# Spreading the routing weights of a mixture of experts over the partitions from SBUF instead of from a DRAM copy

## Chip, cores and metric

One Trainium2 chip, all 8 cores. Each core computes one of 8 sequences by itself, with the same program. The time is that of the slowest core on the device, in microseconds (us), as the median of several runs.

## What is computed

A layer with a state space mixer, and after it a layer with a mixture of experts. Only the second concerns the change:

```
h      = layernorm(x)                                  # 512 tokens x 256
probs  = softmax(h @ router_w.T)                       # 512 x 16 experts
comb   = the 4 largest of probs per token, divided by their sum, 0 elsewhere
routed = sum over e of comb[:, e] * ((silu(h @ w_gate[e]) * (h @ w_up[e])) @ w_down[e])
shared = silu(h @ sh_gate) * (h @ sh_up) @ sh_down
x      = x + layernorm(routed + sigmoid(h @ sh_gate_w) * shared)
```

Every expert is computed for all tokens, and `comb` weights the hidden layer. An expert has 176 hidden units.

## The kernel before, in words

The hidden units stand on the partitions, the 512 tokens along the free dimension. The hidden units of the shared expert fill 6 chunks (the last one half), and the 16 x 176 = 2816 hidden units of the experts, laid one behind the other, fill 22 chunks of 128 (`ROUTED_CHUNKS`). A chunk's partitions therefore belong to one or two experts. `expert_rows(r)` at L266 says which: for routed chunk r it gives one or two pairs of a range of partitions and an expert.

For each routed chunk TensorE computes gate and up in `up` (L1204; each product is three float32r matmuls of 128x512, L997 to L999, from values split in a high and a low part), and two steps later the down projection in `down` (L1235; matmuls of 128x256, L1247 to L1249). Between them `hidden` on VectorE (L908) multiplies the gate, after SiLU by ScalarE (L559), with the combination weights (L915) and then with the up product (L918); ScalarE (L569) and VectorE (L930) split the result for the down projection. Banks are used by turns of two: the gate matmuls of step s wait for `hidden_done` of step s - 2.

The weights that L915 needs are the tile `spread[r % 3]`, 128 partitions x 512 tokens: on each partition the row of `comb_t` (16 experts x 512 tokens, SBUF, written by VectorE at L896) of the expert that this hidden unit belongs to. The tiles are filled by DMA, since a row has to get onto other partitions. There are 3 of them (`SPREAD_SLOTS`), each with a semaphore of its own, `spread_loaded0` to `spread_loaded2`.

All these DMAs are issued by SP, in an order written out by hand (L310 to L321). SP waits for `comb_t_done`, stores `comb_t` in the DRAM tensor `comb_scratch`, waits until the store has landed, and then goes through the 22 routed chunks: from the fourth on it waits until L915 of the chunk three before is done (`weighted_done`), then issues the one or two parts of the spread, and one load of expert weights (`load_raw`, L294, 384 KB, which has its own wait for a free slot) as long as there are any left, which is for the first 19 chunks. Weight loads and spreads thus lie on the same queue. The 9 weight loads before them were issued earlier.

```
sp.wait_ge(sem("comb_t_done"), 1)
sp.dma_start(comb_dram, comb_t[:]).then_inc(sem("comb_stored"), 16)
sp.wait_ge(sem("comb_stored"), 16)
```

SP has one more DMA in which both sides lie in SBUF: L307 copies partitions 64 to 127 of `bc_act` to each half of the partitions of `c_act`, 128 KB each time, at about 24 us.

Of the kernel before, what the change touches and what calls it, by code (L numbers as in the profile page):

```python
# [7 lines left out]
SEQ, D_MODEL = 512, 256  # L8
# [3 lines left out]
EXPERTS, TOP_K, I_MOE, I_SHARED = 16, 4, 176, 704  # L12
# [24 lines left out]
RAW_SLOTS, W_SLOTS, H_SLOTS, SPREAD_SLOTS = 3, 6, 3, 3  # L37
# [26 lines left out]
def w_cols(c):  # L64

    return slice(0, U_OFF) if c == SHARED_CHUNKS - 1 else slice(0, W_COLS)
# [25 lines left out]
def sandwich_kernel(nc, x, w_in, w_out, small_d, gates_w, moe_w, ident_d, causal_d, later_d, index_d, out):  # L92
    F32, F32R, U32 = mybir.dt.float32, mybir.dt.float32r, mybir.dt.uint32
# [5 lines left out]
    def sem(name):  # L99
        if name not in sems:  # L100
            sems[name] = whole.enter_context(nc.semaphore(name))
        return sems[name]
# [8 lines left out]
    def alloc(name, shape, dt=F32):  # L111
        return whole.enter_context(nc.sbuf_tensor(name, shape, dt))
# [8 lines left out]
    def tokens(q):  # L121
        return slice(q * P, (q + 1) * P)
# [7 lines left out]
    def steps_of(i):  # L130
        return slice(i * PAIR, (i + 1) * PAIR)
# [3 lines left out]
        return slice(h // 2 * STATE, (h // 2 + 1) * STATE)  # L135

    with whole:
        comb_dram = nc.dram_tensor("comb_scratch", (EXPERTS, SEQ), F32, kind="Internal").ap()


        ident = alloc("ident", [P, P])
        causal = alloc("causal", [P, P])
        later = alloc("later", [P, P])
# [69 lines left out]
        comb_t = alloc("comb_t", [EXPERTS, SEQ])  # L213
# [14 lines left out]
        spread = [alloc(f"spread{i}", [P, SEQ]) for i in range(SPREAD_SLOTS)]  # L228
# [37 lines left out]
        def expert_rows(r):  # L266

            first = r * P // I_MOE
            cut = min((first + 1) * I_MOE - r * P, P)
            parts = [(slice(0, cut), first)]  # L270
            return parts + ([(slice(cut, P), first + 1)] if cut < P else [])
# [7 lines left out]
        with nc.Block() as block:  # L279
            @block.sync  # L280
            def _(sp):
                w_in_v = w_in.rearrange("(k p) n -> p k n", p=P)
                x_v = x.rearrange("(q p) d -> p q d", p=P)

                for i in range(2):
                    sp.dma_start(x_in[:, steps_of(i), :], x_v[:, steps_of(i), :]).then_inc(sem(f"x_loaded{i}"), 16)
                for i, cols in enumerate(W_IN_PARTS):
                    sp.dma_start(win_raw[:, :, cols], w_in_v[:, :, cols]).then_inc(sem(f"win_loaded{i}"), 16)
                sp.dma_start(causal[:], causal_d).then_inc(sem("causal_loaded"), 16)
                sp.dma_start(w_o[:], w_out.rearrange("(h p) n -> p h n", p=P)).then_inc(sem("wo_loaded"), 16)  # L290
                sp.dma_start(rw_raw[:], gates_w.rearrange("(k p) e -> p k e", p=P)).then_inc(sem("rw_loaded"), 16)
                sp.dma_start(index[:], index_d).then_inc(sem("index_loaded"), 16)

                def load_raw(c):  # L294

                    if c >= RAW_SLOTS:
                        sp.wait_ge(sem("w_lo_done"), c - RAW_SLOTS + 1)
                    sp.dma_start(raw[c % RAW_SLOTS][:, w_cols(c)], moe_w[c, :, w_cols(c)]).then_inc(sem(f"raw_loaded{c % RAW_SLOTS}"), 16)


                sp.wait_ge(sem("win_lo_done"), len(W_IN_PARTS))
                for c in range(RAW_SLOTS):
                    load_raw(c)

                sp.wait_ge(sem("silu_bc_done"), 1)
                for half in range(2):
                    sp.dma_start(c_act[half * STATE:(half + 1) * STATE, :], bc_act[STATE:P, :]).then_inc(sem(f"c_copied{half}"), 16)  # L307
                for c in range(RAW_SLOTS, W_SLOTS + RAW_SLOTS):
                    load_raw(c)
                sp.wait_ge(sem("comb_t_done"), 1)  # L310
                sp.dma_start(comb_dram, comb_t[:]).then_inc(sem("comb_stored"), 16)
                sp.wait_ge(sem("comb_stored"), 16)
                for r in range(ROUTED_CHUNKS):
                    if r >= SPREAD_SLOTS:

                        sp.wait_ge(sem("weighted_done"), r - SPREAD_SLOTS + 1)
                    for rows, e in expert_rows(r):
                        sp.dma_start(spread[r % SPREAD_SLOTS][rows, :], comb_dram[e:e + 1, :].to_broadcast(
                            [rows.stop - rows.start, SEQ])).then_inc(sem(f"spread_loaded{r % SPREAD_SLOTS}"), 16)
                    if W_SLOTS + RAW_SLOTS + r < CHUNKS:  # L320
                        load_raw(W_SLOTS + RAW_SLOTS + r)  # L321
                for q in range(QS):
                    sp.wait_ge(sem(f"final_done{q}"), 1)
                    sp.dma_start(out[tokens(q), :], final[:, q, :]).then_inc(sem("out_stored"), 16)
                sp.wait_ge(sem("out_stored"), 16 * QS)
# [1030 lines left out]
```

## Time and profile before

| | us |
|---|---|
| median of 3 runs | 190.28 (190.26 to 190.38) |
| the profiled execution's own time | 190.22 |
| its span on the slowest core, core 3 | 188.4 |
| spans of the 8 cores | 183.7 to 188.4 |
| TensorE busy | 173.4 (92% of the span) |
| VectorE, ScalarE, GpSimd busy | 110.2, 86.4, 82.9 |
| read from DRAM | 19.12 MB |

The span runs from the first to the last instruction of a core; the time also holds what lies around it. Engines are named PE (TensorE), PEld (its weight loads), DVE (VectorE), ACT (ScalarE), POOL (GpSimd) and SP; SPq is the issue of a DMA by SP. The busy time of TensorE counts matmuls that overlap once. The DMA share is the mean busy share of the core's 16 DMA engines, from which nothing follows yet of the bytes that they moved; those are in the line GB/s. Some names of tiles in the profile are those of the memory: `win_hi`, `win_lo` and `win_raw` are also the slots of the expert weights, `seg_hi` and `seg_lo` the split hidden values, and `bank` any PSUM bank.

### The profile page before, as it was taken

The page shows a single profiled execution, that of the slowest core. Times are in us where ns is not written, and L with a number is a line of the kernel's source. Part 1 is how long each engine was busy: PE and PEld are TensorE (multiplying, and loading weights), DVE is VectorE, ACT ScalarE, POOL GpSimd, SP SyncE. Part 2 cuts the span into 40 slices and gives each one's busy share as a digit, 9 for nine tenths or more (in the row PEclk, how much of TensorE's full clock was granted, in tenths as well). Part 3 has the DMA queues.
Part 4 walks back from the last instruction along what each step waited for, and adds up shares of the span by engine and source line. Part 5 has one row for each costly group of instructions (what it writes and reads, how often), then busy time and mean ns, then how long its engine had stood idle before and what let it go on. Part 6 is the DMA issues. An engine that isn't in the chain of part 4 may idle for free.

```text
span 188.4 us, 2853 instructions; the slowest of 8 cores (183.7 to 188.4 us)
## 1 busy us (share of the span) xinstructions
PE 173.4 (92%) x1012; PEld 147.7 (78%) x1012; DVE 110.2 (59%) x249; ACT 86.4 (46%) x151; POOL 82.9 (44%) x73
## 2 busy tenths in 40 slices
PE   5589999998999999999399999999999999999970
PEld 4275878796789989987288888888888888888870
DVE  0775896787867648950575465445554554445564
ACT  3144869961843544470344554454444544442222
POOL 2455299756749400191064444444433334450002
PEclk9957999999999999999759999999999999999998
DMA  4860720000422320008995757695545676320003
GB/s 114 204 208 12 239 56 0 5 0 18 147 64 83 96 76 0 2 10 58 230 296 166 150 174 187 140 175 140 155 140 147 175 176 160 99 60 3 0 0 111
DMA packets 11359, 20.14 MB, mean 107 GB/s; under 512 B 1856, under 2 KB 4544, under 8 KB 11344
## 3 DMA queue, kind: packets, MB, share of 16 engines
q1 hardware_dynamic: 10912, 19.80, 41.2%
q10 hardware_dynamic: 432, 0.15, 0.4%
q8 instruction: 8, 0.13, 0.3%
q14 instruction: 7, 0.06, 0.1%
HBM read 19.12 MB, written 0.56 MB: 104 GB/s over the span
## 4 chain that ended last, share of the span: by engine, by line
PE 82%; DMA 9%; DVE 3%; POOL 1%; issue 1%; SPq 1%; ACT 1%; POOLq 1%; DVEq 0%
PE bank L997 17%; PE bank L998 16%; PE bank L999 16%; PE bank L1247 7%; PE bank L1248 7%; PE bank L1249 6%; DMA spread<-comb_scratch 4%; PE bank L1160 4%; DMA win_raw<-in_W_in 4%; PE bank L1100 2%; DMA comb_scratch<-comb_t 1%; PE bank L1115 1%; PE bank L1143 1%; PE bank L1042 1%; PE bank L1095 1%
## 5 line engine op out<-in xcount | busy, mean ns | idle before, releaser
L370 POOL TENSOR_TENSOR w_lo<-win_raw,w_hi 128x768 fp32r<-128x768 f32 x15 | 27.9, 1865 | 36.8 <-ACT w_hi L508 36.2
L569 ACT ACTIVATE seg_hi<-bank 128x512 fp32r<-128x512 f32 (+2 forms) x34 | 17.8, 523 | 50.8 <-DVE bank L918 50.8
L370 POOL TENSOR_TENSOR win_lo<-win_raw,win_hi 128x768 fp32r<-128x768 f32 (+1 forms) x13 | 23.4, 1800 | 28.8 <-ACT win_hi L508 28.2
L915 DVE TENSOR_TENSOR weighted<-bank,spread 128x512 f32<-128x512 f32 x22 | 15.2, 691 | 31.2 <-ACT bank L559 24.1
L997 PE MATMUL bank<-xt_hi,win_hi 128*128 128x512 f32 (+2 forms) x82 | 31.1, 379 | 0.2 <-POOL win_lo L343 0.2
L998 PE MATMUL bank<-xt_lo,win_hi 128*128 128x512 f32 (+2 forms) x82 | 30.7, 374 | 0.0
L997 PE MATMUL bank<-xt_hi,w_hi 128*128 128x512 f32 (+1 forms) x72 | 27.1, 377 | 3.8 <-DVE bank L918 3.4
L999 PE MATMUL bank<-xt_hi,win_lo 128*128 128x512 f32 (+2 forms) x82 | 30.6, 373 | 0.0
L930 DVE TENSOR_TENSOR seg_lo<-bank,seg_hi 128x512 fp32r<-128x512 f32 (+2 forms) x34 | 20.3, 596 | 17.1 <-ACT seg_hi L569 17.0
L999 PE MATMUL bank<-xt_hi,w_lo 128*128 128x512 f32 (+1 forms) x72 | 26.6, 370 | 0.0
L998 PE MATMUL bank<-xt_lo,w_hi 128*128 128x512 f32 (+1 forms) x72 | 26.6, 369 | 0.0
L918 DVE TENSOR_TENSOR bank<-weighted,bank 128x512 f32<-128x512 f32 (+2 forms) x34 | 20.5, 602 | 6.6 <-PE bank L999 5.6
L559 ACT ACTIVATE bank<-bank 128x512 f32<-128x512 f32 x22 | 12.8, 583 | 14.2 <-PE bank L999 14.2
L997 PEld LDWEIGHTS bank<-xt_hi,w_hi 128*128 128x128 f32 x72 | 14.1, 196 | 6.0 <-issue 4.1
L997 PEld LDWEIGHTS bank<-xt_hi,win_hi 128*128 128x128 f32 (+1 forms) x82 | 15.9, 194 | 3.2 <-issue 1.1
L999 PEld LDWEIGHTS bank<-xt_hi,win_lo 128*128 128x128 f32 (+1 forms) x82 | 15.8, 193 | 3.1 <-issue 0.6
L998 PEld LDWEIGHTS bank<-xt_lo,win_hi 128*128 128x128 f32 (+1 forms) x82 | 15.9, 194 | 2.3 <-issue 0.3
L1247 PE MATMUL bank<-w_hi,seg_hi 128*128 128x256 f32 x60 | 17.1, 285 | 0.0
L1248 PE MATMUL bank<-w_lo,seg_hi 128*128 128x256 f32 x60 | 17.0, 283 | 0.0
L1249 PE MATMUL bank<-w_hi,seg_lo 128*128 128x256 f32 x60 | 16.9, 282 | 0.0
L999 PEld LDWEIGHTS bank<-xt_hi,w_lo 128*128 128x128 f32 x72 | 14.1, 196 | 2.3
L998 PEld LDWEIGHTS bank<-xt_lo,w_hi 128*128 128x128 f32 x72 | 14.1, 196 | 1.7
(171 smaller groups left out, 332.2 us busy)
## 6 DMA issues: line engine op xcount, KB each, us to landing
win_raw<-in_moe SPq DMA_DIRECT2D x27, 384.0 KB, 3.8
spread<-comb_scratch SPq DMA_DIRECT2D x8, 256.0 KB, 4.6
spread<-comb_scratch SPq DMA_DIRECT2D x4, 224.0 KB, 4.0
spread<-comb_scratch SPq DMA_DIRECT2D x4, 192.0 KB, 4.6
spread<-comb_scratch SPq DMA_DIRECT2D x4, 160.0 KB, 3.6
x_in<-in_x SPq DMA_DIRECT2D x2, 256.0 KB, 4.5
win_raw<-in_W_in SPq DMA_DIRECT2D x2, 256.0 KB, 7.4
win_raw<-in_W_in SPq DMA_DIRECT2D x1, 512.0 KB, 9.2
```

The lines of the kernel that those rows point to most:

```text
L370: nc.gpsimd.tensor_tensor(w_lo[slot_of(c)][:, w_cols(c)], raw[c % RAW_SLOTS][:, w_cols(c)], f32(w_hi[slot_of(c)][:, w_cols(c)]), ALU.subtr ...
L559: nc.scalar.activation(p_g[b][:], p_g[b][:], ACT.Silu).then_inc(sem("silu_g_done"), 1)
L569: nc.scalar.activation(h_hi[s % H_SLOTS][rows, cols], hidden_bank(s)[rows, cols], ACT.Copy).then_inc(sem("h_hi_done"), 1)
L915: nc.vector.tensor_tensor(weighted[b][:], p_g[b][:], spread[r % SPREAD_SLOTS][:], ALU.mult).then_inc(sem("weighted_done"), 1)
L918: nc.vector.tensor_tensor(hidden_bank(s)[rows, cols], weighted[b][rows, cols], hidden_bank(s)[rows, cols], ALU.mult).then_inc(sem("hidden_ ...
L930: nc.vector.tensor_tensor(h_lo[s % H_SLOTS][rows, cols], hidden_bank(s)[rows, cols], f32(h_hi[s % H_SLOTS][rows, cols]), ALU.subtract).the ...
L997: nc.tensor.matmul(dst, lh, rh, start=start, stop=False)
L998: nc.tensor.matmul(dst, lh, rl, start=False, stop=False)
L999: return nc.tensor.matmul(dst, ll, rh, start=False, stop=stop)
L1247: nc.tensor.matmul(dst, hh[:, tokens(q)], hi, start=(s == (0, EARLY)[q // PAIR] and q % PAIR == 0), stop=False, skip_group_check=True)
L1248: nc.tensor.matmul(dst, hh[:, tokens(q)], lo, start=False, stop=False, skip_group_check=True)
L1249: last = nc.tensor.matmul(dst, hl[:, tokens(q)], hi, start=False, stop=(s in (EARLY - 1, FIRST_ROUTED - 1, len(STEPS) - 1)), skip_group_ch ...
```

## The change

The DRAM tensor, the store into it and the wait for the store are gone. The spreads read `comb_t` directly: the source of each part is row e of `comb_t`, that is one partition, with a second dimension of step 0 that repeats it for each partition of the destination.

```diff
     with whole:
-        comb_dram = nc.dram_tensor("comb_scratch", (EXPERTS, SEQ), F32, kind="Internal").ap()
...
                 sp.wait_ge(sem("comb_t_done"), 1)
-                sp.dma_start(comb_dram, comb_t[:]).then_inc(sem("comb_stored"), 16)
-                sp.wait_ge(sem("comb_stored"), 16)
                 for r in range(ROUTED_CHUNKS):
                     if r >= SPREAD_SLOTS:
 
                         sp.wait_ge(sem("weighted_done"), r - SPREAD_SLOTS + 1)
                     for rows, e in expert_rows(r):
-                        sp.dma_start(spread[r % SPREAD_SLOTS][rows, :], comb_dram[e:e + 1, :].to_broadcast(
-                            [rows.stop - rows.start, SEQ])).then_inc(sem(f"spread_loaded{r % SPREAD_SLOTS}"), 16)
+                        sp.dma_start(spread[r % SPREAD_SLOTS][rows, :], comb_t[e:e + 1, :].unsqueeze(1).to_broadcast(
+                            [1, rows.stop - rows.start, SEQ])).then_inc(sem(f"spread_loaded{r % SPREAD_SLOTS}"), 16)
                     if W_SLOTS + RAW_SLOTS + r < CHUNKS:
                         load_raw(W_SLOTS + RAW_SLOTS + r)
```

## Rows read from the trace of the kernel before

**Rows 1.** The page, core 3: span, busy us, and granted clock in 40 equal slices.

```profile
span 188.4 us, 2853 instructions; the slowest of 8 cores (183.7 to 188.4 us)
...
PE 173.4 (92%) x1012; PEld 147.7 (78%) x1012; DVE 110.2 (59%) x249; ACT 86.4 (46%) x151; POOL 82.9 (44%) x73
...
PEclk9957999999999999999759999999999999999998
```

**Rows 2.** Chain of waits around the change: start us, us, what.

```profile
80.64 0.69 DVE comb_t L896
81.34 2.21 DMA comb_scratch<-comb_t
83.57 7.47 DMA spread<-comb_scratch
91.14 0.70 DVE weighted L915
91.86 0.71 DVE bank L918
...
93.47 0.43 PE bank L998
...
100.07 0.23 PE bank L998
```

**Rows 3.** Waits from 80 to 185 us: total us, times, longest.

```profile
DVE weighted L915 <- ACT bank L559: 24.1, 20, 1.3
...
DVE weighted L915 <- DMA spread<-comb_scratch: 7.2, 1, 7.2
...
PE bank L997 <- DVE bank L918: 3.4, 1, 3.4
```

**Rows 4.** Windows of core 3: busy us by engine, clock, DMA share, GB/s.

```profile
83.60:91.10 7.50, 5.72 (x31) 4.48 (x29) 0.39 (x1) 0.49 (x1) 1.82 (x1) 1.00 0.70 75
92.60:98.20 5.60, 5.50 (x14) 4.37 (x15) 3.75 (x7) 3.64 (x6) 2.55 (x2) 0.50 1.03 292
105.00:125.00 20.00, 20.00 (x117) 17.50 (x117) 10.29 (x17) 8.71 (x14) 9.25 (x5) 1.00 0.70 155
```

**Rows 5.** Instructions on the tile spread: ns min/median/max, first and last start.

```profile
L318 SPq DMA_DIRECT2D spread<-comb_scratch x36: 313/428/2750, 83.6 to 165.8; - x36
L915 DVE TENSOR_TENSOR weighted<-bank,spread x22: 680/692/693, 91.1 to 177.7; 128x512 f32<-128x512 f32 x22
```

**Rows 6.** DMA issues of the whole span: count, KB each, median us to landing.

```profile
win_raw<-in_moe SPq DMA_DIRECT2D x27, 384.0 KB, 3.8
spread<-comb_scratch SPq DMA_DIRECT2D x8, 256.0 KB, 4.6
...
spread<-comb_scratch SPq DMA_DIRECT2D x4, 32.0 KB, 3.9
```

**Rows 7.** DMA queues from 22 to 30 us in 40 slices, and an issue.

```profile
DMA  7542111000000299589800000000000000000000
GB/s 307 230 169 108 77 46 46 15 0 0 0 0 0 61 225 215 143 226 225 195 21 0 0 0 0 0 0 0 0 0 0 0 0 0 0 0 0 0 0 0
...
23.58 1.16 SPq L307 DMA_DIRECT2D c_act<-bc_act  x2
```

**Rows 8.** DMA queues from 150 to 160 us, in 40 slices of 0.25 us.

```profile
GB/s 184 258 209 270 381 381 356 168 86 107 66 25 8 0 0 0 111 98 221 319 381 356 258 229 266 78 74 74 25 49 74 8 0 111 37 111 246 393 418 336
```

**Rows 9.** Timeline of the end: start us, us, instruction.

```profile
177.72 0.69 DVE L915 TENSOR_TENSOR weighted<-bank,spread 128x512 f32<-128x512 f32 x1 [1.30 <-ACT bank L559]
...
179.94 0.69 DVE L930 TENSOR_TENSOR seg_lo<-bank,seg_hi 128x512 fp32r<-128x512 f32 x1 [0.66 <-ACT seg_hi L569]
...
182.45 0.28 PE L1249 MATMUL bank<-win_hi,seg_lo 128*128 128x256 f32 x1
```

**Rows 10.** Core 0: a wait of TensorE, and a window.

```profile
PE bank L997 <- DVE bank L918: 1.8, 1, 1.8
...
88.00:100.00 12.00, 10.18 (x58) 8.57 (x57) 7.11 (x12) 5.05 (x9) 3.71 (x2) 1.00 0.67 194
```

## The prediction

> **What bounds the kernel now.** I read the page first: TensorE is busy 92% of the span and the granted clock stays at the upper level but for a few slices [rows 1]. So the span is TensorE's own work plus the stretches where it waits. The chain of waits around the change shows the one stretch of that kind in the second half [rows 2]: `comb_t` is written at 80.64, its copy to DRAM takes 2.21 us to land, the first row of weights that the vector engine needs comes another 7.47 us after its issue, and only then do the products at L915 and L918 free the bank that the next gate matmul waits for. The waits say the same from the other side: VectorE stood 7.2 us for the spread, TensorE 3.4 us for VectorE [rows 3]. Of TensorE's clock the windows show 1.00 up to 91.1, half of it (1.2 instead of 2.4 GHz) after the idle stretch, and 1.00 again later [rows 4]; the matmul steps of 0.43 us instead of 0.23 in the chain are that lower level. From there on every routed chunk takes 4.12 us: the 22 instructions of L915 start from 91.1 to 177.7, so (177.7 - 91.1) / 21 [rows 5]. In that stretch a spread is never waited for again: the 7.2 us are a single wait, the other waits of L915 are ScalarE's [rows 3].
>
> **What the change removes.** One DMA issue and one wait on SP: 83.57 - 81.34 = 2.23 us between `comb_t` ready and the first spread issued [rows 2]. Nothing else is on SP's queue in that time, and behind the wait stood all spreads and all 19 weight loads of the stage. Taken alone this pulls the first product forward by 2.23 us, of TensorE's 3.4 us idle time, and may save the clock's fall as well. Nothing is added in count: 36 spread issues before and after, the same 22 x 128 rows of 2 KB, 22 x 262,144 B = 5.77 MB, in the same order between the same 19 weight loads of 384 KB (7.47 MB) [rows 6]. The issue of a spread costs SP 0.43 us in the middle [rows 5], and I leave that as it is.
>
> **What the change moves.** The source of these 5.77 MB. Each part of a spread reads one row of 2 KB 16 to 128 times; before, from DRAM, now from a single partition of SBUF. This is the open price, since no DMA of the trace reads one partition. The bounds: at best such a read is no slower than from DRAM, where a whole spread lands in 4.6 us beside the weight loads [rows 6]. At worst it goes by the number of partitions. The copy of 64 partitions to `c_act` is the only traffic from SBUF to SBUF, and its 0.2 us slices reach 226 GB/s with the engines up to 90% busy [rows 7]; the same engines reach 418 GB/s where 128 partitions are loaded [rows 8]. Half the partitions, about half the rate. If that went on in proportion, one partition would give 226 / 64 = 3.5 GB/s, and 5.77 MB would take 1,600 us. Between these I take the width of one engine's path, 418 / 16 = 26.1 GB/s, because a path of the memory must be at least as wide as what one DMA engine moves through it, and because the half rate says that the side of SBUF touched, not the count of engines, sets the rate there. All 16 engines then queue for the one row. A spread of 128 rows takes 262,144 B / 26.1 GB/s = 10.0 us, against the 4.12 us that TensorE needs for a chunk, and the 22 of them 221.0 us.
>
> The Trainium skill has this rule (SBUF — State Buffer, "Door 1: The DMA port swizzle"): partitions reach the DMA fabric through 16 ports of about 27.2 GB/s, and a transfer touching partitions 0 to 3 alone was measured at 27.6 GB/s. By that rule 64 partitions on one side are 8 ports, 218 GB/s, and the trace's 226 agrees; the 22 spreads would take 5.77 MB / 27.2 GB/s = 212 us, and the sum below would be 311.
>
> **The sum.** All on the queue of DMA, which is then the bound. It starts when `comb_t` is ready, 81.3 [rows 2]. First bytes come 1.0 us after an issue (`c_act`: issued at 23.6, first traffic in the slice at 24.6 [rows 7]). The spreads take 221.0 us. The 19 weight loads lie on the same rings between them: at 418 GB/s 17.9 us if they stood wholly in line, nothing if an engine does its share while the others keep the row busy; an engine that is done with its share of a spread goes on at once, so I take a quarter, 4.5 us. Then the tail: after the last spread L915, L918, ScalarE's L569 and L930 take 2.9 us with their gaps (177.72 to 180.63); the last down step is 12 matmuls of 0.12 us, 1.4 us, or 2.5 at the lower clock, say 2.0; from its end at 182.7 to the span's end are 5.7 us [rows 9]. That makes 10.6. Span: 81.3 + 1.0 + 221.0 + 4.5 + 10.6 = 318.4. The profiled execution took 190.22 us with a span of 188.4, so 1.8 us lie around it; it stands 0.06 us below the median of the runs, which I leave out. Forecast **320 us**.
>
> What is hidden: TensorE's work per chunk. It is 4.12 us at the full clock and, its steps going from 0.23 to 0.43 us [rows 2], 7.7 at the lower one, both under 10.0. So the lower clock, which its 6 us pauses will bring, costs only in the tail. The weight loads and splits run ahead of need, and the removed 2.23 us only shift the start. Also hidden: the first wait, 7.47 us before, grows to about 10, but that is the first of the 22 spreads in the sum.
>
> **Rivals.**
> *One partition reads as fast as DRAM* (faster). For it: all 16 engines can be given rows, since every part has a multiple of 16 rows (32 KB to 256 KB in steps of 32) [rows 6], and the first spread from DRAM was slow itself, 75 GB/s in the mean of its stretch [rows 4]. Then 2.23 us come off TensorE's 3.4 us of idle time, leaving 1.15 us. Core 0 waited 1.8 us there, and its clock stayed at 1.00 [rows 10]; so the fall on core 3 would likely go too: its 5.6 us at half speed [rows 4] do what 2.8 us do at the full one. 190.2 - 2.2 - 2.8 = **185.2**. It decides at the rate at which spread and weights fit in a chunk: 4.12 us less 0.94 for 384 KB at 418 GB/s leave 3.18 us for 262,144 B, 82 GB/s. The Trainium skill has a sentence for it too: in the summary of the same page SBUF to SBUF is reckoned at the fabric's 436 GB/s; by that a spread would take 0.6 us.
>
> *In between*: the row is read at 60 GB/s or so, near the 75 of the first stretch. A spread then takes 4.4 us, with weights 5.3, and 22 x (5.3 - 4.12) = 26 us come on, less 2.2: **214**.
>
> *Less than one engine's width*: if the single partition gives half a path, 13 GB/s, the spreads take 442 us and the sum is **541**.
>
> *One engine does all of it*: the source's access pattern now begins with a dimension of 1, and if the transfer were split by it, one engine would move everything at 26.1 GB/s. The price is the same 221 us, with the weights' share in line at the full 17.9: **334**. I count it in with the forecast. Against it stands the Trainium skill (DMA: Bandwidth & Descriptors, "Why a DMA increments its semaphore by 16 and not by 1"), by which the slowest dimension that isn't 1 decides; no run here shows it.
>
> *Nothing gained*: the read is quick, but the first spread lands when it did, because the two weight loads and two spreads queued with it hold it back: **190**.
>
> **How the numbers follow.** The forecast with its one-engine variant has 0.83, in between 0.03, less than one width 0.04, faster 0.09, nothing 0.01. The row for the half rate carries this: it excludes neither end by itself, but it speaks against a read side without limits. The forecast's own range is 280 to 420: below, a path of 30 GB/s with the weights hidden (192 us, so 287) and a little less; above, a path that 16 readers use at 75% (295 us, with 17.9 for the weights 407). That range holds 0.80 of the chance, mostly the forecast's; both ends of the price, 185 and 541 or more, stay outside with the other cases. A measurement of this kernel can tell some 0.2%, 0.4 us, from no change. Faster 0.09, same 0.01, slower 0.90.
>
> **What would show it.** Right: the wait of VectorE L915 for the spread grows from one of 7.2 us to some 20 of about 6; spreads land 10 to 30 us after issue; L915 starts 10.0 to 10.6 us apart; the DMA share stays near 1 while the slices show 25 to 40 GB/s, higher only where weights pass; TensorE's busy share falls to between 55% and 80%, by how long its clock stays at the lower level in the stage. If the one engine is the cause, the DMA share is near 0.06 instead. Wrong: L915 4.12 us apart and one wait of about 5 us, which is the faster case; or a spacing between, which gives the rate of a row directly as 262,144 B over the spacing.

## The result, and the profile after

The changed kernel takes 303.99 us (median of 4 runs, 303.78 to 304.75), the kernel before on the same chip 190.27. The ratio is 1.598, with a 95% interval of 1.594 to 1.603: the change costs 114 us. Some executions fall in a slower state, in which the cores of one die or both take longer; the medians and ratios from here on are of the fast executions.

Lines below L138 have moved up by 3 to 5: L910 is the former L915, L913 the former L918, L992 to L994 the former L997 to L999, L313 the issue of the spreads. The slowest core is core 0; all spans lie between 300.7 and 302.0 us.

The page of the changed kernel (span, busy time, then granted clock, DMA share and GB/s in 40 slices of 7.55 us), against [rows 1]:

```profile
span 302.0 us, 2852 instructions; the slowest of 8 cores (300.7 to 302.0 us)
...
PE 204.9 (68%) x1012; PEld 169.7 (56%) x1012; DVE 109.3 (36%) x249; ACT 84.5 (28%) x151; POOL 82.7 (27%) x73
...
PEclk9799999999995887778877976959865798977875
DMA  6641005130199998998998999999998899989822
GB/s 138 190 156 35 3 0 140 52 110 0 9 27 79 79 79 43 63 97 71 80 70 37 77 81 83 67 39 79 80 80 45 105 45 79 79 27 29 29 9 69
```

TensorE has fallen from 92% to 68% busy. From the twelfth slice on, the DMA engines are 0.8 to 0.9 busy and more, and move 27 to 105 GB/s until the last weights are in: they are busy and hardly anything flows. The waits of the changed kernel from 80 to 300 us (total, times, longest) say for what, against [rows 3]:

```profile
DVE weighted L910 <- DMA spread<-comb_t: 146.8, 22, 9.3
...
PE bank L992 <- DVE bank L913: 73.9, 20, 5.6
```

One wait of 7.2 us has become 22 of 6.7 us in the mean, one for each routed chunk. The starts of L910 and of the spread's issues, against [rows 5], and the landing times, against [rows 6]:

```profile
L313 SPq DMA_DIRECT2D spread<-comb_t x36: 539/2060/9007, 80.7 to 268.6; - x36
L910 DVE TENSOR_TENSOR weighted<-bank,spread x22: 691/692/693, 92.7 to 290.3; 128x512 f32<-128x512 f32 x22
...
DMA to landing us min/median/max: 7.9/14.6/21.6
```

From 92.65 to 290.31 there are 21 intervals, 9.41 us each where there were 4.12. The DMA queues of the changed kernel from 150 to 200 us, in slices of 1.25 us, against [rows 8], show what sets that interval:

```profile
DMA  9988869898888899988889998998598988989988
GB/s 54 29 26 26 39 161 146 57 44 26 26 26 45 211 100 66 29 26 26 26 60 229 82 67 26 28 31 26 99 288 28 28 26 26 28 93 190 115 28 26
```

The line has a floor, 26 GB/s again and again with all engines 0.8 to 0.9 busy, and peaks of 160 to 288 GB/s where a weight load of 384 KB passes. 26 GB/s is one engine's share of the peak rate (418 / 16, [rows 8]), while a busy share of 0.8 to 0.9 means that nearly all sixteen are at work on it. And the floor gives way at places that can be told. The timeline of VectorE in the changed kernel, L910 alone (start, duration, in brackets the wait before it):

```profile
121.64 0.69 DVE L910 TENSOR_TENSOR weighted<-bank,spread 128x512 f32<-128x512 f32 x1 [6.58 <-DMA spread<-comb_t]
...
131.45 0.69 DVE L910 TENSOR_TENSOR weighted<-bank,spread 128x512 f32<-128x512 f32 x1 [6.78 <-DMA spread<-comb_t]
...
140.46 0.69 DVE L910 TENSOR_TENSOR weighted<-bank,spread 128x512 f32<-128x512 f32 x1 [5.97 <-DMA spread<-comb_t]
...
150.14 0.69 DVE L910 TENSOR_TENSOR weighted<-bank,spread 128x512 f32<-128x512 f32 x1 [6.63 <-DMA spread<-comb_t]
...
179.20 0.69 DVE L910 TENSOR_TENSOR weighted<-bank,spread 128x512 f32<-128x512 f32 x1 [6.86 <-DMA spread<-comb_t]
...
187.02 0.69 DVE L910 TENSOR_TENSOR weighted<-bank,spread 128x512 f32<-128x512 f32 x1 [5.04 <-DMA spread<-comb_t]
...
196.99 0.69 DVE L910 TENSOR_TENSOR weighted<-bank,spread 128x512 f32<-128x512 f32 x1 [7.20 <-DMA spread<-comb_t]
...
236.06 0.69 DVE L910 TENSOR_TENSOR weighted<-bank,spread 128x512 f32<-128x512 f32 x1 [7.24 <-DMA spread<-comb_t]
...
243.55 0.69 DVE L910 TENSOR_TENSOR weighted<-bank,spread 128x512 f32<-128x512 f32 x1 [4.71 <-DMA spread<-comb_t]
...
253.25 0.69 DVE L910 TENSOR_TENSOR weighted<-bank,spread 128x512 f32<-128x512 f32 x1 [6.91 <-DMA spread<-comb_t]
```

Most chunks are 9.6 to 9.8 us apart; 9.67 us is the median, and 262,144 B / 9.67 us = 27.1 GB/s. Three intervals in the midst are shorter: 9.01 (131.45 to 140.46), 7.82 (179.20 to 187.02) and 7.49 (236.06 to 243.55). They end at chunks 5, 10 and 16, counted from 0. An expert has 176 rows, a chunk 128, so expert 3 ends in chunk 5, expert 7 at the end of chunk 10 and expert 11 in chunk 16. (The last interval, 8.20, ends with the last spread, behind which nothing is queued.) Only where the source passes from partition 3 to 4, 7 to 8 and 11 to 12 do two spreads help each other; at the other borders between experts nothing is gained. That looks like a limit that four neighbouring partitions share, and the experiments test it.

### The profile page after: what moved, and what is told of

Its sections match the earlier page's. It is cut to its first block, busy times and chain, and to the rows that moved or that the text cites. A ratio compares the mean times of both kernels' runs of the same rounds, so it can differ in the third digit from the quotient of the medians.

```text
span 302.0 us, 2852 instructions; the slowest of 8 cores (300.7 to 302.0 us)
## 1 busy us (share of the span) xinstructions
PE 204.9 (68%) x1012; PEld 169.7 (56%) x1012; DVE 109.3 (36%) x249; ACT 84.5 (28%) x151; POOL 82.7 (27%) x73
## 4 chain that ended last, share of the span: by engine, by line
DMA 43%; SPq 26%; PE 22%; DVE 3%; POOL 1%; issue 1%; ACT 1%; POOLq 0%; DVEq 0%
DMA spread<-comb_t 41%; SPq L313 14%; SPq L295 12%; PE bank L992 4%; PE bank L994 4%; PE bank L993 4%; PE bank L1155 2%; DMA win_raw<-in_W_in 2%; DVE weighted L910 1%; PE bank L1095 1%; PE bank L1242 1%; PE bank L1244 1%; PE bank L1243 1%; PE bank L1110 1%; POOL w_lo L365 1%
## 5 line engine op out<-in xcount | busy, mean ns | idle before, releaser
L910 DVE TENSOR_TENSOR weighted<-bank,spread 128x512 f32<-128x512 f32 x22 | 15.2, 692 | 146.8 <-DMA spread<-comb_t 146.8
L992 PE MATMUL bank<-xt_hi,win_hi 128*128 128x512 f32 (+2 forms) x82 | 38.7, 472 | 39.4 <-DVE bank L913 36.5
L992 PE MATMUL bank<-xt_hi,w_hi 128*128 128x512 f32 (+1 forms) x72 | 31.6, 438 | 37.8 <-DVE bank L913 37.4
L992 PEld LDWEIGHTS bank<-xt_hi,win_hi 128*128 128x128 f32 (+1 forms) x82 | 19.3, 236 | 45.1 <-issue 41.7
L992 PEld LDWEIGHTS bank<-xt_hi,w_hi 128*128 128x128 f32 x72 | 16.1, 224 | 42.4 <-issue 39.7
L994 PE MATMUL bank<-xt_hi,win_lo 128*128 128x512 f32 (+2 forms) x82 | 37.0, 452 | 0.0
L993 PE MATMUL bank<-xt_lo,win_hi 128*128 128x512 f32 (+2 forms) x82 | 36.9, 450 | 0.0
L993 PE MATMUL bank<-xt_lo,w_hi 128*128 128x512 f32 (+1 forms) x72 | 29.7, 413 | 0.0
L994 PE MATMUL bank<-xt_hi,w_lo 128*128 128x512 f32 (+1 forms) x72 | 29.2, 406 | 0.0
L994 PEld LDWEIGHTS bank<-xt_hi,win_lo 128*128 128x128 f32 (+1 forms) x82 | 19.8, 242 | 4.5 <-issue 0.5
L993 PEld LDWEIGHTS bank<-xt_lo,win_hi 128*128 128x128 f32 (+1 forms) x82 | 20.1, 245 | 3.5 <-issue 0.3
L913 DVE TENSOR_TENSOR bank<-weighted,bank 128x512 f32<-128x512 f32 (+2 forms) x34 | 20.4, 601 | 4.1 <-PE bank L994 2.5
L1242 PE MATMUL bank<-win_hi,seg_hi 128*128 128x256 f32 (+1 forms) x52 | 15.7, 302 | 5.3 <-DVE seg_lo L925 5.3
L994 PEld LDWEIGHTS bank<-xt_hi,w_lo 128*128 128x128 f32 x72 | 16.0, 223 | 3.1
```

The source lines that it names most:

```text
L910: nc.vector.tensor_tensor(weighted[b][:], p_g[b][:], spread[r % SPREAD_SLOTS][:], ALU.mult).then_inc(sem("weighted_done"), 1)
L913: nc.vector.tensor_tensor(hidden_bank(s)[rows, cols], weighted[b][rows, cols], hidden_bank(s)[rows, cols], ALU.mult).then_inc(sem("hidden_ ...
L992: nc.tensor.matmul(dst, lh, rh, start=start, stop=False)
L993: nc.tensor.matmul(dst, lh, rl, start=False, stop=False)
L994: return nc.tensor.matmul(dst, ll, rh, start=False, stop=stop)
L1242: nc.tensor.matmul(dst, hh[:, tokens(q)], hi, start=(s == (0, EARLY)[q // PAIR] and q % PAIR == 0), stop=False, skip_group_check=True)
```

## The experiments

The theory, called the path theory in the expectations: a group of four neighbouring partitions shares one path to the DMA engines of some 27 GB/s, so a spread takes 262,144 B / 27 GB/s whatever reads it. Its main rival, the row theory: every partition has such a limit for itself. Further rivals: a cost per descriptor, a repeat in the source that is slow by itself, and trouble from issuing the transfers earlier. The kernel before ran in each group on the same chip, with medians of 189.4, 189.5 and 189.4 us.

**The removed wait alone.** The source is a row of an input in DRAM, so nothing need be stored; the routed part gets other weights by this.

```diff
-                        sp.dma_start(spread[r % SPREAD_SLOTS][rows, :], comb_t[e:e + 1, :].unsqueeze(1).to_broadcast(
-                            [1, rows.stop - rows.start, SEQ])).then_inc(...)
+                        sp.dma_start(spread[r % SPREAD_SLOTS][rows, :], w_in[e:e + 1, 0:SEQ].to_broadcast(
+                            [rows.stop - rows.start, SEQ])).then_inc(...)
```

> The spreads read rows of the input W_in in DRAM (so the routed part is weighted by other numbers), as soon as comb_t is ready, with no store and no wait for it. This is the removed wait alone, with a fast source. If the source partition is what made the change slow, this is near the faster case: 185 to 188 us, first spread issued at about 81, VectorE's wait for it 4 to 5 us instead of 7.2. If issuing all these transfers 2.2 us earlier, or the order on the queue, were the trouble, it would be slower than 190.

Measured: 184.85 us, a ratio of 0.976 (0.968 to 0.984). VectorE's wait for the spreads is 0.8 us on the slowest core and at most 3.3 in all on the others, less than expected. So with a fast source the half of the change that takes away the store and the wait saves 4.5 us, and the source of the spreads costs the 114 us and these on top.

**Experts on other partitions.** `comb_t` is written with every expert four times, at partitions 4e to 4e + 3, by a wider product on VectorE (`comb` becomes 128x256 instead of 128x64) ahead of the transposes; the spread reads one of the four.

```diff
+        comb = alloc("comb", [P, QS, EXPERTS, 4])
-        comb_t = alloc("comb_t", [EXPERTS, SEQ])
+        comb_t = alloc("comb_t", [4 * EXPERTS, SEQ])
...
-comb_t[e:e + 1, :].unsqueeze(1).to_broadcast([1, rows.stop - rows.start, SEQ])
+comb_t[4 * e:4 * e + 1, :].unsqueeze(1).to_broadcast([1, rows.stop - rows.start, SEQ])
```

> As the changed kernel, but expert e lies on partition 4e instead of e. Path theory (four neighbouring partitions share one path of 27 GB/s to the DMA engines): a spread still reads one partition, so chunks inside an expert stay 9.6 us apart; but at each of the 15 borders between experts two paths are read at once, where the changed kernel has that at 3 borders only (experts 3 to 4, 7 to 8, 11 to 12, where its spacing fell by 0.7 to 2.2 us). With about 1.5 us for each of 12 more borders, 18 us less: 286 us. Row theory (each partition has a limit of its own, neighbours are free): no change, 304 us.

Measured: 271.85 us, 32 less than the changed kernel. The row theory would have none of it, since no DMA reads more partitions than before. The path theory had 18 us; its sign is right and its size too small. I had taken the gain of a border from the changed kernel's three; here every border changes the group, so the up to three spreads under way lie on different groups more often. That this makes the rest of the 32 us is my reading and not tested. The starts of L910 on the slowest core of this run (there L911) lie 3.4 to 11.1 us apart, where the changed kernel has 7.5 to 10.0:

```profile
L911 DVE TENSOR_TENSOR weighted<-bank,spread x22: 690/692/693, 92.8 to 258.4; 128x512 f32<-128x512 f32 x22
```

That is (258.4 - 92.8) / 21 = 7.89 us in the mean, against 9.41.

**Eight copies, 16 partitions apart or side by side.** These differ in the place of the copies, and with it in the order in which the product that writes `comb` repeats its input; that product takes 0.69 us in both. Eight partitions are read by a spread. In both the source's first dimension is 8, and between the weight loads the DMA share is 0.5 at most, that of 8 of 16 engines. Side by side, eight partitions are two groups of four. Copies 16 apart lie in eight groups by neighbourhood alone; the expectation counts them as four paths, which no run shows, and with four or with eight a spread stays under the time of a chunk.

```diff
 # copies 16 apart: comb[P, QS, 8, EXPERTS], partition 16 j + e
+comb_t[e::EXPERTS, :].unsqueeze(1).to_broadcast([8, (rows.stop - rows.start) // 8, SEQ])
 # copies side by side: comb[P, QS, EXPERTS, 8], partition 8 e + j
+comb_t[8 * e:8 * e + 8, :].unsqueeze(1).to_broadcast([8, (rows.stop - rows.start) // 8, SEQ])
```

> comb_t holds 8 copies of the 16 rows, at partitions e, e+16, e+32 and so on, and a spread reads 8 partitions instead of one. Path theory: these 8 partitions lie on 4 paths, 109 GB/s, 2.4 us for a spread and 0.9 for the weights beside it, under the 4.12 us of a chunk: 185 to 190 us. Row theory: 8 x 27 GB/s, 1.2 us, the same time. If a repeat in the source (a step of 0) is itself slow, whatever the partition: still near 300 us.

> The same 8 copies, but next to each other at partitions 8e to 8e+7. Path theory: 2 paths, 54 GB/s, 4.8 us for a spread, 4.8 to 5.8 with the weights, over the 4.12 us of a chunk: 22 x 0.7 to 1.7 us more, 200 to 225 us. Row theory: no difference from the run with copies 16 apart, 185 to 190 us.

Measured: 184.52 us 16 apart (ratio 0.974, 0.968 to 0.980), 206.07 us side by side (1.089, 1.080 to 1.097). Same bytes, rows, number of engines and repeats, and 21.5 us between them. This speaks for the path theory and against both the row theory and a repeat that is slow by itself. The run side by side, the tile `spread` (starts) and the waits from 78 to 200 us:

```profile
L911 DVE TENSOR_TENSOR weighted<-bank,spread x22: 690/692/693, 88.6 to 193.4; 128x512 f32<-128x512 f32 x22
```

```profile
DVE weighted L911 <- DMA spread<-comb_t: 48.8, 20, 4.8
...
PE bank L993 <- DVE bank L914: 13.6, 12, 1.6
...
PE bank L1243 <- DVE seg_lo L926: 3.3, 1, 3.3
```

(193.4 - 88.6) / 21 = 4.99 us per chunk, over the 4.12 that TensorE takes, and VectorE waits in 20 of 22 chunks.

**Sixteen copies, on 16 engines.** Two tiles with eight experts each, copy j of expert e at partition 8j + e mod 8, four more transposes.

```diff
+        comb = alloc("comb", [P, QS, 2, 16, 8])
+        comb_t = [alloc(f"comb_t{i}", [P, SEQ]) for i in range(2)]
...
+comb_t[e // 8][e % 8::8, :].unsqueeze(1).to_broadcast([16, (rows.stop - rows.start) // 16, SEQ])
```

> Two tiles of 16 copies (experts 0 to 7 and 8 to 15), copy j of expert e at partition 8j + e mod 8: a spread reads 16 partitions, on 8 paths by the path theory, 218 GB/s, 1.2 us, and on all 16 engines. TensorE has 4 more transposes, 0.6 us, VectorE about 1.2 us more beside it. If the first wait still costs in the run with 8 copies (VectorE waited 2.0 us there, TensorE not at all), this is up to 1 us faster; if nothing of it is on the path, it is the 0.6 us of transposes slower: 184 to 186 us.

Measured: 186.96 us, ratio 0.988 (0.983 to 0.994), 1 us above the range. The wait for the spread is shorter (1.5 us at most on any core, against 1.8 to 2.0 with eight copies), and it didn't matter, since TensorE waits in neither. The additions cost more than the 0.6 us of transposes. The tile `comb` in this run, on the slowest core, 7:

```profile
L1273 PE MATMUL bank<-ident,comb x8: 272/273/301, 80.7 to 84.5; 128*128 128x128 f32 x8
L892 DVE TENSOR_TENSOR comb<-picked,rkept x2: 692/1525/2358, 79.7 to 80.4; 128x512 f32<-128x512 f32 x2
```

and a window of this run (TensorE's busy time first):

```profile
80.00:85.00 5.00, 3.84 (x30) 3.42 (x29) 4.34 (x7) 1.84 (x5) 2.41 (x2) 1.00 0.00 0
```

One of the two widening products took 2.36 us instead of 0.69, and TensorE lost 1.16 us between 80 and 85 us. It is the second, on all 8 cores (2.35 to 2.36 us), and on each it ends 0.54 to 0.55 us after the end of GpSimd's 128x768 product of L368 beside it (core 7: 80.15 to 82.17, the two products of `comb` 79.74 to 82.71). In the run with eight copies the single product begins 0.4 us before GpSimd's and takes 0.69. So it seems that the second product was held until GpSimd's was through; no run tests that.

**Half the bytes.** The spread copies the first 256 tokens' weights, and L910 uses them for both halves of the tokens.

```diff
-sp.dma_start(spread[...][rows, :], comb_t[e:e + 1, :]...[1, rows.stop - rows.start, SEQ])
+sp.dma_start(spread[...][rows, 0:HALF], comb_t[e:e + 1, 0:HALF]...[1, rows.stop - rows.start, HALF])
```

> As the changed kernel, but a spread copies only the first 256 tokens of the row, which serve for both halves (so the second half of the tokens gets other weights). Same descriptors in number, half the bytes. Rate theory (bytes through one path): 4.8 us for a spread, with the weights 4.8 to 5.8 us apart: 200 to 225 us, as in the run with 2 paths. Count theory (128 repeated reads cost a fixed time each): still 9.6 us apart, 304 us.

Measured: 197.44 us, ratio 1.044 (1.037 to 1.051), 2.6 us below the range of the rate theory, a hundred from the count theory. The tile `spread` of this run:

```profile
L910 DVE TENSOR_TENSOR weighted<-bank,spread x22: 690/691/693, 88.4 to 185.3; 128x512 f32<-128x512 f32 x22
...
DMA to landing us min/median/max: 5.7/8.6/11.9
```

(185.3 - 88.4) / 21 = 4.61 us per chunk against 9.41: 0.49 of the time for half the bytes, with the same number of rows and of issues and the same weight loads of 384 KB. So it is a rate, and neither a cost per descriptor nor the issue by SP; and the weight loads cost nothing beside it that shows (in line they would add 0.94 us each at 418 GB/s).

**Four copies side by side.**

```diff
+comb_t[4 * e:4 * e + 4, :].unsqueeze(1).to_broadcast([4, (rows.stop - rows.start) // 4, SEQ])
```

> 4 copies next to each other at partitions 4e to 4e+3. Path theory: still one path, 27 GB/s, 9.6 us for a spread: 260 to 310 us, near the 272 of the run with experts 4 apart and one copy. Row theory: 4 x 27 GB/s, 2.4 us, 185 to 190 us.

Measured: 301.06 us, from two executions. The row theory is out by 110 us. But the cores fall in two groups, the even ones with spans of 295.7 to 299.1, the odd ones with 238.9 to 241.7, and in the second execution likewise (296.1 to 299.5 and 241.6 to 243.0). The odd ones lie below the expected range. The DMA queues of core 0 and then of core 1 in this run, from 160 to 200 us in slices of 1 us:

```profile
DMA  2852222222222951222772222216722222222238
GB/s 81 237 156 31 25 47 27 25 25 33 69 46 45 218 168 46 51 36 42 139 227 25 25 25 25 25 18 151 297 67 31 25 25 25 26 40 25 43 61 248
```

```profile
DMA  6222484222277222276222772222783224862222
GB/s 202 58 62 66 99 283 139 53 65 61 65 178 251 59 59 70 82 217 213 55 60 70 146 261 57 45 69 80 133 274 79 75 71 74 210 168 63 68 79 75
```

The share of 0.2 is that of 4 of 16 engines, as the source's first dimension of 4 lets one expect. Core 0 shows the floor of 25 GB/s. Core 1 shows 25 GB/s only at the start of the stage and later about 60: more than one path. That engines have drifted apart and read two experts at once would fit, but nothing here shows it, nor why only odd cores do so; this stays open.

**Where the 5 us of the removed wait lie.** The kernel before, store and wait in place, but its spreads read the rows of the input.

```diff
-comb_dram[e:e + 1, :].to_broadcast([rows.stop - rows.start, SEQ])
+w_in[e:e + 1, 0:SEQ].to_broadcast([rows.stop - rows.start, SEQ])
```

> The kernel before with its store and its wait, but the spreads then read rows of the input W_in in DRAM (so the routed part is weighted by other numbers). The run without store and wait gave 184.9 us, 5 less than the kernel before, more than the 2.2 us of the wait. If the wait's 2.2 us and the clock that falls with it are the whole, this is 190 us again. If the first spreads from the scratch tensor were slow by themselves (7.5 us there, 3.4 from the input), VectorE waits about 3 us here, TensorE not at all, and this is 185 to 186 us.

Measured: 187.90 us, ratio 0.993 (0.989 to 0.997), between the two. My guess that the scratch tensor is slow by itself holds for a small part at most: on core 3 the first spread, from the input, took 7.14 us from issue to use, near the 7.47 of [rows 2]. The chain of waits of core 3 in this run:

```profile
80.93 1.91 DMA comb_scratch<-comb_t
...
82.85 7.14 DMA spread<-in_W_in
...
92.42 0.43 PE bank L998
```

On cores 2, 4 and 6 VectorE waited 3.2 to 3.9 us and TensorE not at all; in the kernel before TensorE waited on all eight. What makes the first spreads slow on some cores isn't settled. With the store and the wait gone, TensorE waited for this on no core in the first run; in its repetition below it did on core 3 alone, for 0.6 us, where the first spread took 6.91.

**The store put back on the slow version.**

```diff
+                sp.dma_start(comb_dram, comb_t[:]).then_inc(sem("comb_stored"), 16)
+                sp.wait_ge(sem("comb_stored"), 16)
```

> The changed kernel with the store and the wait for it put back; the spreads still read one partition of SBUF. The DMA rings are the bound from the first spread on, so the later start shows in full: 2.2 us more than the changed kernel's 304.0, 306 us. If the first spreads were bound by something else, no difference.

Measured: 306.12 us, 2.1 more than the 303.99 of the changed kernel, in another group of runs (3.4 if both are set against the kernel before of their group). On the slowest core of each, the first L910 (here L915) starts 14.1 us after `comb_t` is ready instead of 12.0, and the spacing after it is 9.41 us in both, with the short intervals at the same three places (9.05, 7.59 and 7.28). As expected: with the DMA as the bound, the wait shows in full.

**Two of them again, side by side.**

> The run with 8 copies 16 partitions apart once more, on another chip perhaps and with more rounds, for the ratio to the kernel before: 0.97 to 0.98, 184.5 us where the kernel before takes 190.

> The run that reads rows of W_in in DRAM without store and wait once more, beside the one with 8 copies: the removed wait alone. Its ratio was 0.976 and that of the same reads behind the store and the wait 0.993, on different chips: 0.975 to 0.98 again, and no difference from the run with 8 copies beyond 0.3%.

Measured: 184.87 us, ratio 0.976 (0.972 to 0.980) with eight copies; 184.69, ratio 0.975 (0.971 to 0.979) with rows of the input. They agree within 0.1%. The waits for the spread in the run with eight copies, and its window of the first routed chunks (TensorE busy us first, the clock third from the end):

```profile
DVE weighted L911 <- DMA spread<-comb_t: 1.8, 1, 1.8
```

```profile
83.00:100.00 17.00, 17.00 (x92) 14.27 (x91) 10.61 (x20) 8.54 (x15) 8.50 (x5) 1.00 0.69 199
```

TensorE is busy for all of the 17 us and its clock stays at the upper level, against [rows 4]. This version leaves nothing out and beats both kernels: 4.6 us less than the one before in its group, 119 less than the change.

## Why the prediction was right, point by point

**The mechanism.** Right in what bounds the kernel: forecast 320 us, measured 303.99. The one partition as source became the bound, every spread is waited for (22 waits; I had said some 20 of about 6 us, they are 6.7), the DMA share stays near 0.9, the floor of the slices is 26 GB/s, and TensorE's busy share of 68% lies in the 55% to 80% that I gave. The variant in which one engine does all of it is excluded by the DMA share: it would be 0.06. The run with rows of the input, the one with halved bytes and the two with eight copies show the cause. One limit stays: that there are groups of four partitions rests on the three borders, on the run with the experts 4 apart and on those with 4 and 8 copies side by side, of which the one with 4 has an unexplained half.

**What the rate rested on.** The rows of the kernel before left it open between 3.5 GB/s and the rate at which DRAM was read. That a path is as wide as what one DMA engine moves was an argument and not a reading; it came out close (26.1 against 27.1), but no run shows why the two widths should agree, and the sum did not use that neighbours share one. So the number was in part a good guess.

**The sum.** It gave 318.4 for the span, measured 302.0. From `comb_t` to the last L910 it had 1.0 + 221.0 + 4.5 = 226.5 us; core 0 needed 290.3 - 80.7 = 209.6. The term mis-sized is mostly the rate: 26.1 GB/s was taken from a peak slice, and the spacing inside an expert shows 27.1, so 212.7 us for 22 spreads. The three borders between groups of four give back 4.7 us more, which I had not seen, and the last interval 1.5. The weights were to cost 4.5 us in line, a quarter that I had no row for, and cost nothing that shows. The first spread took 12.0 us instead of 11.0. For the same reasons the starts of L910 are 9.41 us apart in the mean, below the 10.0 to 10.6 that I gave as the sign of being right. The Trainium skill's figure (SBUF — State Buffer, "Door 1: The DMA port swizzle") of 27.2 GB/s per port was the nearer one: by it the sum was 311 for the time, against 303.99, and this case's spacing inside an expert, 27.1 GB/s, agrees with it. Its port map has four neighbours together, and the three borders agree with that too.

**The tail.** 10.6 us predicted, 302.0 - 290.3 = 11.7 measured: the last down step took 2.9 us at the lower clock where I had 2.0.

**The clock.** I had counted on the lower level in the stage. Wrong in degree: between 92.65 and 290.31 the mean granted clock of core 0 is 0.80, so it goes back and forth between its levels: 

```profile
92.65:290.31 197.66, 120.59 (x492) 99.01 (x492) 45.50 (x70) 36.75 (x61) 35.02 (x19) 0.80 0.90 64
```

It cost nothing outside the tail, since VectorE waited for the spread in all 22 chunks, at either level.

**The landing times.** Predicted 10 to 30 us after issue, measured 7.9 to 21.6, with a median of 14.6: some came sooner. SP itself was held up at the issue (a median of 2.06 us instead of 0.43), so spreads were issued later than they would have been at the 0.43 us that I had left as it was. That cost nothing here, as the DMA engines were busy all the while.

**The removed wait.** 2.23 us predicted; 2.1 measured where the DMA is the bound. Where it is not, the whole half-change is worth 4.5 to 4.9 us, for which the rival with a fast source had 2.2 + 2.8 = 5.0 and 185.2 us; the runs with a fast source and no store gave 184.5 to 184.9, leaving aside the one with sixteen copies.

**The threshold.** 82 GB/s for the source was to part faster from slower. At 27 GB/s a path, copies in two groups (54) were slower, and copies 16 apart (109 at least) faster.

## What to carry to other kernels

A DMA that repeated one partition of SBUF ran at about 27 GB/s here, though nearly all 16 engines worked on it; work out bytes over that rate before comparing it with the round trip through DRAM that it saves. If a broadcast from SBUF is wanted, write the source several times in places that don't lie together (here at 0.69 us of VectorE for a wider `comb` instead of 0.22, and the same four transposes) and let the first dimension of the source walk the copies. And judge the two halves of such a change apart: here one was worth -5 us and the other +119.

## What was not expected of the hardware

While the spreads were held back at their source, their issue was held back too: the median of SP's issue of a spread went from 0.43 to 2.06 us, with 9.0 us at most. In the run with four copies side by side, even and odd cores ran the same program in 299 and 242 us at the most. With sixteen copies, the same product of VectorE took 0.69 us the first time and 2.36 the second, on every core, beside one of GpSimd.
